# A causal convolution by odd-frequency spectra on TensorE in place of Toeplitz matrices and DRAM round trips

### Which function is being tuned?

```python
K = _s4d_kernel(log_dt, A_real, A_imag, C_real, C_imag, seq_len)   # (128, 64)
u_f = jnp.fft.rfft(u, n=2 * seq_len, axis=1)
k_f = jnp.fft.rfft(K, n=2 * seq_len, axis=-1).T
y = jnp.fft.irfft(u_f * k_f[None], n=2 * seq_len, axis=1)[:, :seq_len] + D * u
x = _layernorm(x + gelu(y))
# eight experts, summed with gates; gate[token, e] = sum_k weights[k] * (ids[k] == e), 64 slots k
x = _layernorm(x + sum_e gate_e * proj_out_e @ relu(proj_in_e @ x))
# feed-forward layer 128 -> 512 -> 128 with a sine in the middle
x = _layernorm(x + ffn(x))
```

### What was edited?

The taps and the tokens are taken to 64 odd frequencies by constant tables on TensorE, multiplied there by VectorE, and brought back by TensorE, with tokens on partitions throughout. The forward transforms of all groups run ahead of the taps. The spectrum product, inverse and gelu of group 0 are in the head, those of groups 1 to 3 in slots of the loop. The gates are made in two halves of the tokens per partition row (`a`), masks half as wide; the second eight masks and sums are in slots 0 to 7. The head's wait for all low weight parts becomes a wait per four blocks, and the FFN coefficients move to slot 13.

```diff
+def dft_table(n):
+    step, freq = np.arange(n)[:, None], np.arange(n)[None, :]
+    turn = ((2 * freq + 1) * step) % (4 * n) * (2.0 * np.pi / (4 * n))
+    parts = [np.cos(turn), -np.sin(turn)]
+    two = np.eye(2)
+    both = [np.kron(two, p) for p in parts] + [np.kron(two, p.T) for p in parts]
+    one = [np.concatenate([np.tile(p / n, (1, 2)), np.zeros((n, 2 * n))]) for p in parts]
+    return np.concatenate(both + one, axis=1).astype(np.float32)
...
+CONV = {
+    1: {"spec_a": 0, "spec_b": 1, "spec_c": 2, "y_inv": 3, "y_gelu": 3, "z1": 4},
+    2: {"spec_a": 10, "spec_b": 11, "spec_c": 12, "y_inv": 14, "y_gelu": 14, "z1": 15},
+    3: {"spec_a": 16, "spec_b": 17, "spec_c": 18, "y_inv": 22, "y_gelu": 22, "z1": 23},
+}
+MASK_SLOTS = range(0, 8)
+FFN_COEFFICIENTS = 13
...
# SyncE
+            sp.dma_start(tab[:, :], TAB).then_inc(S["tab"], 16)
+            sp.dma_start(xs[:, :], x).then_inc(S["x"], 16)
...
-            for c in range(PC):
-                for r in range(2):
-                    sp.dma_start(toep[L * r:L * r + L, c, :],
-                                 bass.AP(kpad.tensor, (PC * r + c) * 2 * L * HQ + HQ, [[HQ, L], [1, L * HQ]])) \
-                        .then_inc(s_toep[c][r], 16)
...
+            sp.wait_ge(S["kp"], 1)
             for i in range(2):
+                store_gates(0, i)
+                sp.wait_ge(s_gstore[i], 32)
+                load_gates(0, i)
+            for i in range(2):
+                store_gates(1, i)
+            sp.wait_ge(s_gstore[2], 32)
+            sp.wait_ge(S["wlo"], 8)
             load_gates(1, 0)
+            sp.wait_ge(s_gstore[3], 32)
             load_gates(1, 1)
-            load_y(2)
             load_gates(2, 0)
...
# ScalarE
+            def spectrum(g, r):
+                act.wait_ge(S["u"], 2 * g + r + 1)
+                av(spec[g][:, GT * r:GT * r + GT], bank[:, (2 * g + r) % 4, :], ACT.Copy).then_inc(S["uev"], 1)
...
+            gate_rows(0, 0)
+            for i in range(2):
+                act.wait_ge(S["hyinv"], i + 1)
+                av(half(head_ps[i], i), half(head_ps[i], i), ACT.Gelu).then_inc(S["hgelu"], 1)
...
+            gate_rows(0, 1)
+            def gelu(g):
+                act.wait_ge(S["yinv"], g)
+                av(t_ps, t_ps, ACT.Gelu).then_inc(S["ygelu"], 1)
...
# VectorE
-            for e in range(E):
-                if e >= MR:
-                    dve.wait_ge(S["gsum"], 2 * (e - MR + 1))
-                stt(mask[e], ids, float(e), gws, ALU.is_equal, ALU.mult).then_inc(S["mask"], 1)
+            def gate_mask(a, e):
+                n = E * a + e
+                if n >= MR:
+                    dve.wait_ge(S["gsum"], n - MR + 1)
+                at = slice(GT * a, GT * a + GT)
+                stt(mask_ring[n % MR], ids[:, at], float(e), gws[:, at], ALU.is_equal, ALU.mult).then_inc(S["mask"], 1)
+            for e in range(4):
+                gate_mask(0, e)
+            def filtered(g, i, n):
+                both = [[GT, 2], [P, n], [1, P]]
+                spread = [[0, 2], [0, n], [1, P]]
+                at = P * i
+                tt(view(by_re, both, at), view(spec[g], both, at), view(kf[:, :], spread), ALU.mult)
+                link(tt(view(by_im, both, at), view(spec[g], both, at), view(kf[:, :], spread, P), ALU.mult))
+                o = slice(P * i, P * (i + n))
+                q = slice(GT + P * i, GT + P * (i + n))
+                tt(by_re[:, o], by_re[:, o], by_im[:, q], ALU.subtract)
+                return tt(by_im[:, o], by_im[:, o], by_re[:, q], ALU.add)
+            dve.wait_ge(S["kf"], 1)
+            dve.wait_ge(S["uev"], 2)
+            for i in range(2):
+                filtered(0, TH * i, TH).then_inc(S["specd"], 1)
+            gate_mask(0, 4)
+            gate_mask(0, 5)
...
+            gate_mask(0, 6)
+            gate_mask(0, 7)
...
# TensorE
+            for n in range(2 * G):
+                g, r = divmod(n, 2)
+                if n >= 4:
+                    pe.wait_ge(S["uev"], n - 3)
+                mm(bank[:, n % 4, :], part(r), grp(xs, g), start=True, stop=True).then_inc(S["u"], 1)
...
+            def inverse(dst, at, done):
+                mm(dst, part(2), by_re[:, at], start=True, stop=False)
+                mm(dst, part(3), by_im[:, at], start=False, stop=True).then_inc(S[done], 1)
```

More of the change, by code:

```diff
@@ L3 @@
 import concourse.bass as bass
+import numpy as np
 from concourse import mybir
@@ L34 @@
 SLOTS = {
-    "y_turn": -14, "z1": -14, "stats1": -13, "var1": -12, "rstd1": -11, "norm1a": -8, "norm1b": -10,
+    "stats1": -12, "var1": -11, "rstd1": -10, "norm1a": -8, "norm1b": -9,
     "xt_turn": -5, "xt_high": -5, "xt_low": -3,
@@ L66, in s4d_moe_ffn_decoder @@
     B = T // L
+    TAB = nc.inline_tensor(dft_table(L), name="dft_table").ap()
     E, F = gates.shape[0], w1.shape[1]
@@ L99, in s4d_moe_ffn_decoder @@
         prod = gate_g[0]
+        HT = T // G
         win_raw, wout_raw = gate_g[1][:, 0:NB * P], gate_g[1][:, NB * P:2 * NB * P]
@@ L102, in s4d_moe_ffn_decoder @@
         gws = gate_g[2][:, 1024:2048]
[L104 to L110, removed]
+        MR = 4
+        mask_ring = [gate_g[2][:, 2048 + 512 * i:2560 + 512 * i] for i in range(MR)]
+        tbuf = sb("tbuf", [P, 2 * T])
+        spec = [tbuf[:, 2 * GT * g:2 * GT * g + 2 * GT] for g in range(G)]
         hid = [tbuf[:, 512 * i:512 * i + 512] for i in range(FB)]
@@ L115, in s4d_moe_ffn_decoder @@
         scr = sb("scr", [P, 7168])
-        xrev = scr[:, 0:2048]
-        gsum = scr[:, 2048:4096]
-        y_gelu = scr[:, 4096:6144]
+        gsum = scr[:, 2560:3584]
+        by_re, by_im = scr[:, 4096:5120], scr[:, 5120:6144]
         w1_raw = scr[:, 6144:6656]
@@ L124, in s4d_moe_ffn_decoder @@
         y_sb = scr[:, 6656:7168]
-        y_t = [scr[:, 4096 + 512 * i:4608 + 512 * i] for i in range(2)]
-        fin = [scr[:, 5120:5632], y_t[0]]
+        fin = [scr[:, 5120:5632], scr[:, 4096:4608]]
         xt_h, xt_l = sb("xt_h", [P, T], F32R), sb("xt_l", [P, T], F32R)
@@ L142, in s4d_moe_ffn_decoder @@
         warm = sb("warm", [P, 1])
-        kp = sb("kp", [P, 2 * L])
+        kp = sb("kp", [P, L])
         kt = sb("kt", [L, P])
+        kf = sb("kf", [P, 2 * P])
+        tab = sb("tab", [P, 6 * P])
         fc = sb("fc", [P, 4 * FB + 1])
@@ L156, in s4d_moe_ffn_decoder @@
         xn2 = [scr[:, 3584:4096], scr[:, 5632:6144], ppow[:, :]]
[L157 to L161, removed]
+        zhi, td, te = (scr[:, 192 * i:192 * i + 3 * 2 * N] for i in range(3))
+        tp, tr = (scr[:, 576 + 256 * i:576 + 256 * i + 4 * 2 * N] for i in range(2))
         cff, tbias = sb("cff", [P, FB]), sb("tbias", [P, FB])
@@ L182, in s4d_moe_ffn_decoder @@
         names = (
[L184 to L192, removed]
+            "par tab ffn ids gws x win wout w1 w2 "
+            "nhalf cst exp dre mag rest sin zm zhi inv den qpow pp pq red kp kturn kt kfreq kf dchain pchain "
+            "whi wlo mask gsum gev u uev specd "
+            "hyinv hgelu hz hvar hpower hxn hxt hxth hxtl "
+            "yinv ygelu z1 stats1 var1 rstd1 xn1 xt xth xtl "
             "in gated hi lo out "
@@ L202, in s4d_moe_ffn_decoder @@
         S = {n: sem("s_" + n) for n in names.split()}
-        s_toep = [[sem(f"s_toep{c}_{r}") for r in range(2)] for c in range(PC)]
+        s_gstore = [sem(f"s_gstore{i}") for i in range(4)]
         s_gate = [[sem(f"s_gate{g}_{i}") for i in range(2)] for g in range(G)]
         s_store = [sem(f"s_store{i}") for i in range(2)]
-        s_yhalf = [sem(f"s_yhalf{i}") for i in range(2)]
-        s_yload = [sem(f"s_yload{g}") for g in range(G)]
         s_stats = [S["stats1"], S["stats2"], S["stats3"]]
@@ L229, in slot @@
         def slot(stage, g, f=0):
-            t = LATE.get(g, {}).get(stage, NB * g + SLOTS[stage])
+            t = CONV[g][stage] if stage in CONV[1] else LATE.get(g, {}).get(stage, NB * g + SLOTS[stage])
             return t + F_STEP[g] * f if stage in PER_BLOCK else t
@@ L235, in due @@
             for g in range(G):
-                if stage in PER_BLOCK:
+                if stage in CONV[1]:
+                    if g and CONV[g][stage] == t:
+                        return g
+                elif stage in PER_BLOCK:
                     for f in range(FB):
@@ L271, in _, with store_gates @@
             sp.dma_start(wout_raw, w_out).then_inc(S["wout"], 16)
-            sp.dma_start(xrev, x_rev).then_inc(S["xrev"], 16)
             sp.dma_start(w1_raw, w1).then_inc(S["w1"], 16)
             sp.dma_start(w2_raw, w2).then_inc(S["w2"], 16)
[L275 to L280, removed]
-            for c in range(PC):
-                for r in range(2):
-                    sp.dma_start(toep[L * r:L * r + L, c, :],
-                                 bass.AP(kpad.tensor, (PC * r + c) * 2 * L * HQ + HQ, [[HQ, L], [1, L * HQ]])) \
-                        .then_inc(s_toep[c][r], 16)
-            def store_gates(a):
-                sp.wait_ge(S["gev"], a + 1)
-                for q in range(2):
```

(170 more changed lines are left out.)

35 lines of the change are left out of this document (3 added, 32 removed).

### What did one profiled run look like?

How to read it: one execution, slowest core, us unless ns; L and a number is a source line. 1 busy time by engine, 2 the same in 40 slices (tenths; PEclk the granted TensorE clock), 3 DMA queues, 4 the chain that set the end, 5 groups by cost and what they waited for, 6 DMA issues and landing times.

```text
span 222.3 us, 2748 instructions
## 1 busy us (share of the span) xinstructions
PE 149.1 (67%) x849; PEld 110.5 (50%) x849; DVE 165.0 (74%) x339; ACT 113.5 (51%) x198; POOL 141.2 (64%) x137
## 2 busy tenths in 40 slices
PE   0000099600384999998799996999977898475740
PEld 0000025300253888876688885888855666253520
DVE  3999999400623746499756999898999797979971
ACT  6260004310003474443669775988646878649641
POOL 5799998000206799988597995899784782163322
PEclk9999999975555899999999999999999699959655
DMA  4992393123374899964000000000000010001002
GB/s 126 433 413 87 86 234 71 45 102 93 104 173 159 221 202 235 210 204 149 8 0 1 0 0 3 0 0 0 1 1 3 0 49 0 0 0 47 0 0 94
DMA packets 12293, 19.76 MB, mean 89 GB/s; under 512 B 5480, under 2 KB 5608, under 8 KB 11768
## 3 DMA queue, kind: packets, MB, share of 16 engines
q1 hardware_dynamic: 12280, 19.61, 30.0%
HBM read 17.38 MB, written 2.23 MB: 88 GB/s over the span
## 4 chain that ended last, share of the span: by engine, by line
PE 43%; DVE 21%; DMA 12%; POOL 11%; issue 7%; ACT 4%; SPq 1%; ACTq 0%; POOLq 0%; DVEq 0%
PE bank L873 12%; PE bank L869 11%; PE bank L870 11%; POOL hb_l L448 9%; DMA scr<-y_dram 6%; DMA y_dram<-scr 4%; PE bank L843 4%; PE bank L877 3%; POOL rs L438 2%; PE bank L858 2%; DVE scr L713 2%; DVE gbuf L664 2%; DVE kp L667 2%; DVE stat L694 1%; DVE scr L762 1%
## 5 line engine op out<-in xcount | busy, mean ns | idle before, releaser
L448 POOL TENSOR_TENSOR hb_l<-scr,hb_h 128x512 fp32r<-128x512 f32 x64 | 86.7, 1374 | 26.6 <-ACT hb_h L528 26.0
L528 ACT ACTIVATE hb_h<-scr 128x512 fp32r<-128x512 f32 x64 | 39.8, 628 | 36.8 <-DVE scr L762 36.7
L762 DVE SCALAR_TENSOR_TENSOR scr<-bank,gbuf 128x512 f32<-128x512 f32 x64 | 43.2, 684 | 20.2 <-PE bank L873 7.7
L877 PE MATMUL bank<-ident,scr 128*128 128x128 f32 x60 | 11.0, 315 | 25.4 <-DMA scr<-y_dram 15.3
L869 PE MATMUL bank<-xt_h,win_h 128*128 128x512 f32 x64 | 27.5, 430 | 0.6 <-ACT xt_h L521 0.6
L438 POOL TENSOR_TENSOR rs<-ve,nhalf 128x4 f32<-128x4 f32 x11 | 13.2, 1199 | 21.0 <-DVE ve L708 21.0
L873 PE MATMUL bank<-xt_l,win_h 128*128 128x512 f32 x64 | 26.4, 413 | 0.0
L870 PE MATMUL bank<-xt_h,win_l 128*128 128x512 f32 x64 | 26.4, 412 | 0.0
L869 PE MATMUL bank<-hb_h,wout_h 128*128 128x512 f32 x64 | 25.6, 400 | 0.0
L870 PE MATMUL bank<-hb_h,wout_l 128*128 128x512 f32 x64 | 25.4, 397 | 0.0
L873 PE MATMUL bank<-hb_l,wout_h 128*128 128x512 f32 x64 | 25.3, 395 | 0.0
(11 more groups left out here) (147 smaller groups left out, 315.3 us busy)
## 6 DMA issues: line engine op xcount, KB each, us to landing
gbuf<-gates SPq DMA_DIRECT2D x8, 1024.0 KB, 16.4
tbuf<-kpad SPq DMA_DIRECT2D x8, 256.0 KB, 5.6
gbuf<-in_w_in_dram SPq DMA_DIRECT2D x1, 1024.0 KB, 6.4
gbuf<-in_w_out_dram SPq DMA_DIRECT2D x1, 1024.0 KB, 8.4
scr<-in_x_rev_dram SPq DMA_DIRECT2D x1, 1024.0 KB, 10.4
xs<-in_x_dram SPq DMA_DIRECT2D x1, 1024.0 KB, 13.2
y_dram<-scr SPq DMA_DIRECT2D x4, 256.0 KB
out_dram<-scr SPq DMA_DIRECT2D x4, 256.0 KB, 2.5
```

The lines of the kernel that those rows point to most:

```text
L448: tt(hb_l[:, n % RING, :], gated[n % RING], hb_h[:, n % RING, :].bitcast(F32), ALU.subtract) \
L528: av(hb_h[:, n % RING, :], gated[n % RING], ACT.Copy).then_inc(S["hi"], 1)
L762: stt(gated[n % RING], h_ps[n % HR], 0.0, gate_g[g % NGB][:, e * GT:(e + 1) * GT], ALU.max, ALU.mult).then_inc(S["gated"], 1)
L877: last = nc.tensor.transpose(dst[:, c * P:(c + 1) * P], src[:, c * P:(c + 1) * P], ident[:, :])
```

### What were the times without the change?

| | us |
|---|---|
| median time / profiled execution's span | 224.46 / 222.3 |
| busy over the span: PE, DVE, ACT, POOL | 149.1, 165.0, 113.5, 141.2 |
| 40 to 60 us: PE, DVE busy of 20 | 4.14, 4.31 |
| 60 to 72 us: PE, DVE busy of 12; granted clock | 7.57, 4.03; 0.50 |
| 82 to 100 us: PE, DVE, POOL busy of 18 | 17.99, 11.91, 16.29 |
| 100 to 120 us: PE, DVE, POOL busy of 20 | 17.99, 14.89, 15.95 |
| 180 to 200 us: PE, DVE busy of 20 | 14.38, 16.80 |

### What happened to the run time?

New time over old: 1.0157, so slower.

The changed kernel took 228.17 us (median of 4 runs, 227.32 to 228.83) where the kernel before took 224.78 us beside it: ratio 1.0157, 95% interval 1.0107 to 1.0207. It is slower by about 1.6%, clear of the noise. The forecast was 208 us, between 200 and 217. The profiled executions differ by 4.7 us (span 227.0 after, 222.3 before).

A forecast was written before the change was run, and what follows sets the result against it. The prediction took transfers before the first gated block, then TensorE's pace in the loop, to bound the kernel. Its sum: 224.5 - 26 (earlier block 0) - 4 (y wait) + 12 (loop work) + 2 (late gates) = 208.5 us; range 200 to 217.

The forecast's parts named there:

- the round trips bounded the kernel, and that the rest only shifts: Head: transfers, not arithmetic, fill the stretch from taps at 21.5 us to block 0 at 66.0; stages after the loop only shift.
- The two half products of the head: Head, after the taps: two half-group spectrum products on VectorE, estimated at 4.5 us.
- the 26 us: Head: the first gated block comes near 40 us in place of 66.0, 26 us earlier.
- The four masks ahead of them: Head, after the taps: half of the masks, half-width at 1 us each, 4 us.
- The charge for work in the loop: Loop's first 24 blocks: 12 us charged for work moved onto VectorE and TensorE.
- late gates: Loop: the second half of the gates comes late, charged 2 us.
- a wait that ends: Loop, block 3: its wait for the second read of y goes away, saving 4 us.
- three products: Loop's first 24 blocks: three spectrum products added to VectorE, 10.5 us.
- 15 us of slack: Loop's first 24 blocks: VectorE has some 15 us of slack against 22 us of added work.
- TensorE's part: Loop's first 24 blocks: eight gate sums and three inverses on TensorE, about 10 us, with almost no slack.
- The way to a slower kernel named: Loop: masks and products stall every early block, gate loads 15 us late for groups 0 and 1: 227 us; slower 0.04.
- The FFN coefficients: Loop's first 24 blocks: FFN coefficients moved onto VectorE there, 4 us.

### Why was the prediction wrong?

The main cause of the outcome: the change brought the start of block 0 (its relu times gate) 15.8 us earlier, by taking DRAM round trips off the head, and put work for VectorE and TensorE into the first 24 slots of the loop, which then took 61.6 us in place of 40.7. With that work shrunk to a few columns the kernel took 206.88 us, and those slots 41.5. Against the forecast the head missed 10.2 us (15.8 of 26) and the loop 10.9 (20.9 lost in place of 10 net). Two steps failed: VectorE's products were priced as if they ran alone, in the head and in the loop, where they waited for GpSimd; and the work put into the loop was set against slack summed over all of its slots, while it landed where less was idle.

- **That the round trips bounded the kernel, and that the rest only shifts: right.** With nothing but the products of the head made faster, block 0 came 6.9 us earlier and block 63 came 7.5 us earlier. From block 24 to 63 both kernels take 75 us.
- **The two half products of the head, put at 4.5 us: wrong, 10.3 us.** This is a term of the 26 us by which block 0 was to come earlier. The products were priced as if they ran alone. They ran while GpSimd split the weights, and an operation of VectorE with two SBUF inputs waited for GpSimd's operation to end: 1.75 us for 512 columns. With GpSimd kept off, the same products took 4.1 us, block 0 came 6.9 us earlier, and the kernel took 220.46 us. That is 7 of the 10 us missed. The four masks ahead of them, put at 4 us, took 5.9, the last three at 1.75 us each beside the same splits. Another 2.5 us was in the diff and not in the sum: two gate sums of the head stand before the first product, on TensorE at half clock. And the sum was added up short: taps at 21.5 us and terms of 4, 4.5, 2, 2 and 5.5 us give 39.5 us for the first product, not 38; it came at 48.5.
- **The charge for work in the loop: wrong by half.** The prediction charged 12 us, 2 us for late gates, and took off 4 us for a wait that ends, so 10 us net. It was 20.9. The first error is the same as in the head: three products priced at 10.5 us took 16.4, a multiplication over 1024 columns up to 1.81 us beside GpSimd's low part (of a block's float32 split) and 1.2 alone. With the low parts shrunk, masks and products took 16.8 us in place of 25.0, and the kernel 217.56 us; how much of that gain is VectorE's wait, and how much the earlier low part or a higher clock, is not told apart. The second error is the overlap: 15 us of slack were set against 22 us of work as one sum. VectorE was in fact idle for 13.4 us of the 24 slots, but the work went into slots 0 to 22, about 12 us of it on each engine into the first eight, where before the change VectorE had 6.1 us idle and TensorE 3.6. After it VectorE was busy for 19.57 and TensorE for 21.69 of the 25.0 us there.
- **TensorE's part, about 10 us with almost no slack: right that it counts, its price open.** In slots 0 to 2 VectorE set the pace at 3.4 us with or without TensorE's additions, which hid behind it. From block 3 to 8 TensorE was busy for all of 14.5 us. With the sums and inverses shrunk the kernel took 222.71 us, 5.5 less, but at a lower granted clock in those slots (0.73 in place of 0.96).
- **The way to a slower kernel named, masks and products that stall every early block and gates 15 us late, 227 us together: half right.** The early blocks stalled. The gates were not late: of the waits of VectorE that the profile names from 45 to 130 us none is for a gate load. That 227 us lies near the measured 228.17 is luck, since half of what was to cause it did not happen.
- **The FFN coefficients, 4 us: wrong in price.** In the head of the kernel before, three of the six four-column operations took 1.10 to 1.19 us; in slot 13 all took 0.15 to 0.16. The rows of before held the wait for GpSimd already, and an operation of four columns that takes over a microsecond was the sign to read (timeline of the kernel before, 21 to 26 us):

```profile
20.68 4.92 POOL L430 TENSOR_TENSOR win_l<-gbuf,win_h 128x512 fp32r<-128x512 f32 x4
...
22.06 1.12 DVE L678 TENSOR_TENSOR tq<-tq,kturn 128x4 f32<-128x4 f32 x1
...
23.21 1.19 DVE L679 SCALAR_TENSOR_TENSOR cff<-tq,fc 128x4 f32<-128x4 f32 x1
24.32 0.16 DVE L680 TENSOR_SCALAR tbias<-rest 128x4 f32<-128x4 f32 x1
```

The Trainium skill, on its page "SBUF — State Buffer", section "SBUF: two separate sides", says that VectorE and GpSimd share a pair of ports under a lock that is held for a whole instruction, so that the loser waits; it names VectorE's operations with two SBUF inputs beside a GpSimd operation that reads SBUF. The traces agree: with the masks in the loop shrunk to 8 columns, one took 1.22 us and ended 0.02 us after GpSimd's operation, while the gating, which reads one input from PSUM, took 0.67 to 0.69 us everywhere.

By arithmetic alone (an estimate), the 7.7 us that the kernel gained with GpSimd kept off the head and the 10.6 with its low parts shrunk would bring 228.2 to about 210 us, near the forecast. Both together were not run, and in the second GpSimd's work was left out, not moved.

### What carries over to other kernels?

Price an operation on VectorE by a row in which its neighbour on GpSimd was as busy as it will be: two SBUF inputs beside a stream of GpSimd operations cost the rest of the running one, however few the columns. When work moves from a wait into a pipelined loop, count slack slot by slot where it lands, on every engine. What a removed round trip hid (here weight splits on GpSimd, masks, gate sums) comes onto the path with it.

### What did the runs show of the hardware?

Beside GpSimd, VectorE's time for two SBUF inputs is a wait and not a lower rate: 8 columns took 1.11 to 1.22 us, 512 took 1.75, alone 0.15 and 0.68. GpSimd loses too: a low part took 1.51 us beside such an operation and 1.26 us without. The granted clock after the change was 0.65 on average from 28.0 to 38.3 us, with TensorE busy for 3.17 of these 10.3 us, then 0.50 up to 50.2 us and 0.66 up to 60.7 us, and 1.00 from 95.0 us on to block 24.
